# Deformable sampling with four images on adjacent partitions and a margin of two, samples stored by channel, and expert ranking by halves of 400 tokens

**Profile.** One profiled execution on the slowest core, in us unless ns is written; L12 is line 12 of the kernel. 1 busy time (PEld: TensorE's weight loads), 2 busy tenths in 40 slices (PEclk: granted clock), 3 DMA queues, 4 the chain that ended last, 5 costly groups with the idle time before them and its releaser, 6 DMA issues. The chain is left out here.

```text
span 1337.1 us, 26255 instructions
## 1 busy us (share of the span) xinstructions
PE 949.9 (71%) x9931; PEld 763.9 (57%) x9931; DVE 674.8 (50%) x1535; ACT 432.3 (32%) x727; POOL 219.6 (16%) x238
## 2 busy tenths in 40 slices
PE   4837777783666549927898557767775999567594
PEld 1337777521343439816787546556535999555473
DVE  1639999715778343155545234656285111146354
ACT  0148888511333212112434322333210111123132
POOL 0143333101000124213112001011002232110100
PEclk9969999895666569958988758968576899869598
DMA  4324444355000257010000060000051897100000
GB/s 122 80 82 130 130 130 130 101 157 142 1 0 0 62 177 214 25 53 2 2 2 2 1 159 2 3 2 2 1 130 42 193 258 181 34 2 3 0 4 20
DMA packets 66324, 92.96 MB, mean 70 GB/s; under 512 B 18164, under 2 KB 53096, under 8 KB 66224
## 3 DMA queue, kind: packets, MB, share of 16 engines
q1 hardware_dynamic: 60720, 85.85, 23.8%
q0 software_dynamic: 5504, 5.70, 2.1%
HBM read 83.93 MB, written 8.12 MB: 69 GB/s over the span
## 5 line engine op out<-in xcount | busy, mean ns | idle before, releaser
L1745 PE MATMUL ps_rows<-stage_strip,stage_hat_y 128*128 128x168 f32 x800 | 132.1, 319 | 49.6 <-ACT stage_hat_y L1712 49.1
L1745 PEld LDWEIGHTS ps_rows<-stage_strip,stage_hat_y 128*128 128x128 f32 x800 | 122.0, 191 | 59.6 <-issue 29.5
L1776 DVE TENSOR_TENSOR stage_product<-ps_rows,stage_hat_x 128x504 f32<-128x504 f32 (+1 forms) x160 | 83.7, 586 | 20.7 <-PE ps_rows L1745 20.6
L1784 DVE TENSOR_REDUCE stage_samples<-stage_product 128x1680 f32 x40 | 76.1, 1903 | 8.5 <-DVE stage_product L1776 7.1
L2548 DVE TENSOR_TENSOR L_ffnhid<-L_ffnact_gate,L_ffnbank_u 128x300 f32<-128x300 f32 x32 | 15.0, 467 | 117.8 <-ACT L_ffnact_gate L2566 117.8
L1727 POOL TENSOR_TENSOR stage_hat_x<-stage_pos_xT,stage_w_window_x 128x280 f32<-128x280 f32 x80 | 53.5, 692 | 112.7 <-DVE stage_product L1776 110.9
L1707 ACT ACTIVATE stage_hat_y<-stage_hat_y,stage_w_minus_row 128x1280 f32<-128x1280 f32 x40 | 54.5, 1362 | 42.1 <-DMA stage_hat_y<-places_y 41.9
L1550 PE MATMUL ps_conv<-stage_w_offset_w,stage_patches 128*100 128x512 f32 x96 | 44.7, 619 | 17.4 <-DMA stage_patches<-in_patchesT 17.4
L1712 ACT ACTIVATE stage_hat_y<-stage_hat_y 128x1280 f32<-128x1280 f32 x40 | 50.1, 1253 | 0.0
L1135 PE MATMUL L_attnbank_q<-L_attnhT,L_attnwq 97*128 97x200 f32 x192 | 42.6, 367 | 6.6 <-DVE L_attnqT L1298 6.3
L1135 PEld LDWEIGHTS L_attnbank_q<-L_attnhT,L_attnwq 97*128 97x128 f32 x192 | 36.0, 209 | 9.2 <-issue 8.4
(11 more groups left out here) (419 smaller groups left out, 2238.0 us busy)
## 6 DMA issues: line engine op xcount, KB each, us to landing
stage_hat_y<-places_y SPq DMA_DIRECT2D x160, 110.0 KB
L_ffn_win<-in_L_ffn_Win SPq DMA_DIRECT2D x10, 1152.0 KB, 8.8
stage_L_ffn_win<-in_L_ffn_Win SPq DMA_DIRECT2D x6, 1152.0 KB, 9.5
L_ffnranks<-stage_ranks SPq DMA_DIRECT2D x16, 400.0 KB, 5.6
L_ffn_win<-in_L_ffn_Win SPq DMA_DIRECT2D x8, 768.0 KB, 12.3
L_ffn_wout<-in_L_ffn_Wout SPq DMA_DIRECT2D x10, 576.0 KB, 6.2
stage_strip<-in_strips SPq DMA_DIRECT2D x160, 23.5 KB
stage_L_ffn_wout<-in_L_ffn_Wout SPq DMA_DIRECT2D x6, 576.0 KB, 6.7
```

Source lines behind the costliest of these rows:

```text
L1745: mm = nc.tensor.matmul(ps[:, p % 2, h, bank, at * cols:(at + 1) * cols], hat_y[:, p, g, h * P:(h + 1) * P], rhs.rearrange("q j c x -> q ( ...
L1776: last = nc.vector.tensor_tensor(split(product[:, p % 2, h, patches[0] * cols:(patches[-1] + 1) * cols]), split(ps[:, p % 2, h, bank, 0:le ...
L1784: nc.vector.tensor_reduce(into, by_window, AX_X, ALU.add).then_inc(s["summed"], 1)
```

**Old kernel.**

| | before |
|---|---|
| time, median of 3 runs | 1356.49 us (1348.5 to 1362.4) |
| the profiled execution, time and span | 1338.76 us, 1337.1 us |
| mean granted TensorE clock of the span | 0.806 |
| granted clock, 100 to 130 us and 130 to 300 us of the span | 1.00, 0.97 |
| busy: TensorE, VectorE, ScalarE, GpSimd | 949.9, 674.8, 432.3, 219.6 us |
| TensorE, one sampling step's 20 matmuls of 168 columns | 3.25 us |
| ScalarE, second pass over row weights (L1712, 1280 elements) | 1.25 us |
| ScalarE, each of two passes over column weights (L1710, L1714, 560 elements) | 0.65 us |

**Task.**

```python
def _deform_conv(x, offset_w, offset_b, dconv_w):
    off = _conv_offsets(x, offset_w, offset_b)      # a convolution, stride 16
    ...
    py = base_y[None, :, None, :] + dy
    px = base_x[None, None, :, :] + dx
    y0 = jnp.floor(py)
    x0 = jnp.floor(px)
    ...
    sampled = gather(y0i, x0i) * (wy0 * wx0)[..., None] + gather(y0i, x1i) * (wy0 * wx1)[..., None] + gather(y1i, x0i) * (wy1 * wx0)[..., None] + gather(y1i, x1i) * (wy1 * wx1)[..., None]
    Wk = dconv_w.reshape(dconv_w.shape[0], C, K)
    out = jnp.einsum('bhwkc,ock->bohw', sampled, Wk)
    return out
...
def _L2_ffn_ref(hidden_states, gate_weight, Wg, Wu, Wd, Ws_g, Ws_u, Ws_d):
    ...
    scores = jax.nn.sigmoid(x @ gate_weight.T)
    capacity = math.ceil(n / E * TOP_K)
    topk_score, topk_ids = jax.lax.top_k(scores.T, capacity)
    ...
    return y + shared
```

**Patch.** The margin around a patch shrinks from 3 to 2, so a window has 20 rows and 12 columns for 22 and 14. The four images of a tile lie on adjacent partitions, 80 in all, and one transfer brings the places of all four; the matmuls still run over 128 rows, of which those past 80 are cleared once. The clearing of the two buffers moves from the test for distant places into the offsets stage. The products of a step are two instructions for four, one of them over three PSUM banks, and the samples are stored by column half and channel, so that the projection reads 400 adjacent columns. In the ranking, each half of 400 tokens has its own 16 partitions and its own 100 best; the two lists are then merged by comparing one with the other read backwards.

```diff
-MARGIN = 3
+MARGIN = 2
 WINDOW = PATCH + 2 * MARGIN
...
 SLABS = CHANNELS * KPOINTS // P
+ROWS_Y = IMG_PER_TILE * WINDOW
+SAMPLE_BUFFERS = 4
+SPAN = PATCH * (GRID - 1) + HALF_COLS + WINDOW_X
+SLOTS = KHALVES * GRID
+PER_BANK = 512 // (IMG_PER_TILE * CHANNELS * WINDOW_X)
...
     saved = [tw.sem(f"offsets_rel_saved_{p}") for p in range(2)]
+    strip_cleared = tw.sem("strip_cleared")
     B = 2
...
+                nc.gpsimd.memset(k.strip[:], 0.0).then_inc(strip_cleared, 1)
+                pool.wait_ge(strip_cleared, 1)
+                nc.gpsimd.memset(k.hat_y[ROWS_Y // QUAD * QUAD:P], 0.0)
                 tiles(pool, step)
...
-    BUFFERS = 4
+    BUFFERS = SAMPLE_BUFFERS
     sems = {kind: {x: tw.sem(f"{kind}_{x}") for x in names} for kind in (NEAR, FAR)}
...
     cols = IMG_PER_TILE * CHANNELS * WINDOW_X
-    BANKS = (range(0, 3), range(3, GRID))
...
-        eng.wait_ge(loads[kind][what][p], 16 * IMG_PER_TILE // BUFFERS * (i - p + BUFFERS))
+        each = 16 * (IMG_PER_TILE if what == "pixels" else 1)
+        eng.wait_ge(loads[kind][what][p], each // BUFFERS * (i - p + BUFFERS))
     with tw.scratch():
-        hat_y = tw.sb("hat_y", [P, BUFFERS, GRID, KPOINTS])
-        strip = tw.sb("strip", [P, BUFFERS, IMG_PER_TILE, CHANNELS, PADDED])
+        hat_y, strip = k.hat_y, k.strip
         window = strip[:, :, :, :, 0:WINDOW_X]
-        hat_x = tw.sb("hat_x", [P, BUFFERS, KHALVES, GRID * IMG_PER_TILE, WINDOW_X])
-        product = tw.sb("product", [P, 2, KHALVES, GRID * cols])
-        part = tw.sb("part", [P, KHALVES * IMG_PER_TILE * GRID * CHANNELS])
-        moved_places = product[0:TILE_TOKENS].rearrange("q b h n -> q (b h n)")[:, 0:TILES * KPOINTS].rearrange("q (t n) -> q t n", t=TILES)
-        any_far(tw, k, clear=(hat_y, strip))
-        with nc.psum_tensor("ps_rows", [P, 2, KHALVES, 2, 512], F32) as ps, nc.Block() as block:
+        hat_x = tw.sb("hat_x", [P, BUFFERS, SLOTS * IMG_PER_TILE, WINDOW_X])
+        product = tw.sb("product", [P, 2, SLOTS * cols])
+        part = tw.sb("part", [P, KHALVES, CHANNELS, GRID * IMG_PER_TILE])
+        moved_places = product[0:TILE_TOKENS].rearrange("q b n -> q (b n)")[:, 0:TILES * KPOINTS].rearrange("q (t n) -> q t n", t=TILES)
+        any_far(tw, k)
+        with nc.psum_tensor("ps_rows", [P, 2, 4, 512], F32) as ps, nc.Block() as block:
...
                     sp.wait_ge(sems[kind]["rows_in_psum"], n - BUFFERS)
+                    version = 0 if kind == NEAR else wy + 1
+                    places = k.rel_d[version].rearrange("(t j h w) c -> t h j (w c)", t=TILES, j=IMG_PER_TILE, h=GRID)[t][ho]
+                    sp.dma_start(hat_y[0:ROWS_Y, p].rearrange("q w c -> q (w c)"),
+                                 places.unsqueeze(1).to_broadcast([IMG_PER_TILE, WINDOW, GRID * KPOINTS])).then_inc(loads[kind]["places"][p], 16)
                     for j in range(IMG_PER_TILE):
-                        q = slice(QUAD * j, QUAD * j + WINDOW)
-                        version = 0 if kind == NEAR else wy + 1
-                        places = k.rel_d[version].rearrange("(t j h w) c -> t h j (w c)", t=TILES, j=IMG_PER_TILE, h=GRID)[t][ho][j:j + 1, :]
-                        sp.dma_start(hat_y[q, p].rearrange("q w c -> q (w c)"), places.to_broadcast([WINDOW, GRID * KPOINTS])).then_inc(loads[kind]["places"][p], 16)
+                        q = slice(WINDOW * j, WINDOW * (j + 1))
                         if kind == NEAR:
...
                     all_loaded(act, kind, "places", i, p)
-                    y = hat_y[:, p].rearrange("q w c -> q (w c)")
-                    nc.scalar.activation(y, y, ACT.Abs, bias=w["minus_row"][:]).then_inc(s["hat_y_abs"], 1)
+                    y = hat_y[0:ROWS_Y, p].rearrange("q w c -> q (w c)")
+                    nc.scalar.activation(y, y, ACT.Abs, bias=w["minus_row"][0:ROWS_Y, :]).then_inc(s["hat_y_abs"], 1)
                     act.wait_ge(s["hat_x_sub"], n)
-                    x = hat_x[:, p].rearrange("q h w x -> q (h w x)")
+                    x = hat_x[:, p].rearrange("q w x -> q (w x)")
                     nc.scalar.activation(x, x, ACT.Abs).then_inc(s["hat_x_abs"], 1)
...
                         grid = w["window_x"][:, h].unsqueeze(2) if kind == NEAR else w["cover_x"][:, wx, :].unsqueeze(1).unsqueeze(1)
-                        x = nc.gpsimd.tensor_tensor(hat_x[:, p, h].rearrange("q (g j) x -> q g j x", j=IMG_PER_TILE), places.unsqueeze(3).to_broadcast(shape),
+                        x = nc.gpsimd.tensor_tensor(hat_x[:, p, h * GRID * IMG_PER_TILE:(h + 1) * GRID * IMG_PER_TILE, :].rearrange("q (g j) x -> q g j x", j=IMG_PER_TILE), places.unsqueeze(3).to_broadcast(shape),
                                                     grid.to_broadcast(shape), ALU.subtract)
...
                     for h in range(KHALVES):
-                        for bank, patches in enumerate(BANKS):
-                            for at, g in enumerate(patches):
-                                left = PATCH * g + HALF_COLS * h
-                                rhs = strip[:, p, :, :, left:left + WINDOW_X] if kind == NEAR else window[:, p]
-                                mm = nc.tensor.matmul(ps[:, p % 2, h, bank, at * cols:(at + 1) * cols], hat_y[:, p, g, h * P:(h + 1) * P], rhs.rearrange("q j c x -> q (j c) x"), start=True, stop=True)
+                        for g in range(GRID):
+                            bank, at = divmod(h * GRID + g, PER_BANK)
+                            left = PATCH * g + HALF_COLS * h
+                            rhs = strip[:, p, :, :, left:left + WINDOW_X] if kind == NEAR else window[:, p]
+                            mm = nc.tensor.matmul(ps[:, p % 2, bank, at * cols:(at + 1) * cols], hat_y[:, p, g, h * P:(h + 1) * P], rhs.rearrange("q j c x -> q (j c) x"), start=True, stop=True)
                     mm.then_inc(s["rows_in_psum"], 1)
...
                     dve.wait_ge(s["summed"], n - 2)
-                    for h in range(KHALVES):
-                        for bank, patches in enumerate(BANKS):
-                            split = lambda x: x.rearrange("q (w c x) -> q w c x", c=CHANNELS, x=WINDOW_X)
-                            windows = len(patches) * IMG_PER_TILE
-                            weights = hat_x[:, p, h, patches[0] * IMG_PER_TILE:patches[0] * IMG_PER_TILE + windows].unsqueeze(2)
-                            last = nc.vector.tensor_tensor(split(product[:, p % 2, h, patches[0] * cols:(patches[-1] + 1) * cols]),
-                                                           split(ps[:, p % 2, h, bank, 0:len(patches) * cols]),
-                                                           weights.to_broadcast([P, windows, CHANNELS, WINDOW_X]), ALU.mult)
+                    full = SLOTS // PER_BANK
+                    for banks, slots in ((slice(0, full), slice(0, full * PER_BANK)), (slice(full, full + 1), slice(full * PER_BANK, SLOTS))):
+                        n_banks, used = banks.stop - banks.start, (slots.stop - slots.start) // (banks.stop - banks.start)
+                        split = lambda x: x.rearrange("q (b w c x) -> q b w c x", b=n_banks, c=CHANNELS, x=WINDOW_X)
+                        weights = hat_x[:, p, slots.start * IMG_PER_TILE:slots.stop * IMG_PER_TILE].rearrange("q (b w) x -> q b w x", b=n_banks).unsqueeze(3)
+                        last = nc.vector.tensor_tensor(split(product[:, p % 2, slots.start * cols:slots.stop * cols]),
+                                                       ps[:, p % 2, banks, 0:used * cols].rearrange("q b (w c x) -> q b w c x", c=CHANNELS, x=WINDOW_X),
+                                                       weights.to_broadcast([P, n_banks, used * IMG_PER_TILE, CHANNELS, WINDOW_X]), ALU.mult)
                     last.then_inc(s["multiplied"], 1)
                     dve.wait_ge(s["multiplied"], n)
-                    into = k.samples[:, ho * TILES + t, :]
-                    by_window = product[:, p % 2].rearrange("q h (a x) -> q (h a) x", x=WINDOW_X)
+                    into = k.samples[:, :, :, bass.ds((ho * TILES + t) * IMG_PER_TILE * GRID, IMG_PER_TILE * GRID)]
+                    by_window = product[:, p % 2].rearrange("q (h w c x) -> q h w c x", h=KHALVES, c=CHANNELS, x=WINDOW_X)
                     if kind == NEAR:
-                        nc.vector.tensor_reduce(into, by_window, AX_X, ALU.add).then_inc(s["summed"], 1)
+                        nc.vector.tensor_reduce(into.rearrange("q h c w -> q h w c"), by_window, AX_X, ALU.add).then_inc(s["summed"], 1)
                     else:
-                        nc.vector.tensor_reduce(part[:], by_window, AX_X, ALU.add).then_inc(s["summed"], 1)
+                        nc.vector.tensor_reduce(part[:].rearrange("q h c w -> q h w c"), by_window, AX_X, ALU.add).then_inc(s["summed"], 1)
                         dve.wait_ge(s["summed"], n)
...
-def any_far(tw, k, clear):
+def any_far(tw, k):
...
-        @block.gpsimd
-        def _(pool):
-            for buffer in clear:
-                nc.gpsimd.memset(buffer[:], 0.0)
```

(60 more changed lines are left out.)

**Effect.** Faster: a run takes 3.0% less time than it did.

The changed kernel takes 1312.75 us (median of 4 runs, 1309.12 to 1317.59) against 1352.49 us (4 runs, 1345.78 to 1362.4) for the kernel before on the same chip: a ratio of 0.9703, 95% interval 0.9628 to 0.9778. Its profiled execution took 1309.12 us (span 1307.5 us, mean granted clock 0.815). Of the runs further down, one (samples read three elements apart) had two of its four executions, the profiled one among them, over 1.5% above its fastest, so no time of the whole kernel is taken from it.

A forecast was written before the change was run, and what follows sets the result against it. VectorE was taken to bound the sampling loop, with ScalarE next; fills 6, loop 13, projection 16 and ranking 10 sum to 45 us off 1356.5, about 1311 us, range 1292 to 1330 us.

The forecast's parts named there:

- one of four terms: Sampling loop of 40 steps: forecast as a gain of 13 us, beside fills 6, projection 16 and ranking 10.
- The projection: Projection's 48 matmuls: contiguous samples cut each from 0.69 to 0.38 us, the total from 33.29 to about 17 us, 16 less.
- The ranking: Ranking's 13 rounds: passes fall from 0.97 to 0.56 us; 16 us off VectorE, less merging, counted as 10 us.
- TensorE's down projection: Behind the last gate: about 11 us, ending almost with the old ranking, so the ranking's gain was counted as 10 us.
- The merge: After the ranking: merging costs some 2.5 us of the 16 us that VectorE saves.
- The fills: Ahead of the sampling loop: fills of 4.36 and 3.76 us move to GpSimd's idle time in the offsets stage, saving about 6 us.
- The sampling loop: Loop of 40 steps: a step falls from 4.15 to about 3.82 us, 40 x 0.33 = 13 us saved.
- can only help: Sampling loop: one transfer of places for four was said only to help its 13 us gain; no size of its own.
- ScalarE would be the next bound behind VectorE: Sampling loop: VectorE falls to about 3.5 us, ScalarE's passes total 3.77 us and bound a step of about 3.82 us.
- The feared fall of the granted clock in the loop: Sampling loop: thinner TensorE work lowers the clock, steps about 5.6 us, kernel about 1381 us; called unlikely, slower kernel 0.02.

**Why the prediction came out right, with one term wrong.**

The time, 1312.75 us, lies within 2 us of the 1311 us forecast, and that closeness is luck: the sum behind it took 45 us off, the rows show 30, and one of four terms has the wrong sign. The medians are 39.7 us apart; the 10 us between that and the spans is the scatter of single executions, and which stretch they stood in is open. Beside the other runs the kernel before had medians of 1347.09 and 1343.93 us, and with four transfers of places for one a stretch that the edit does not touch, from the first gather to the end, took 326.2 us in the profiled execution, for 313.8 us.

- **The projection, forecast 16 us, got 15.3, the largest part of the gain.** The step was that a matmul instruction of 400 columns would fall from 0.69 to about 0.38 us with contiguous samples. It fell to 0.375 us (18.02 us for 48). With the samples put back in their old places alone the 48 took 33.21 us and the kernel 1329.08 us, so the layout is the cause; with samples read three elements apart the 48 took 26.27 us. The pace follows the distance between neighbouring columns of the operand: 0.375 us at 4 bytes, 0.547 us at 12 and 0.69 us at 48, all at a mean granted clock of 0.90 to 0.95. These means hide two levels: where the clock read 1.00 the three took 0.336, 0.520 and 0.688 us, and in the first 3 to 5 us, at 0.50, they took 0.667, 0.667 and 0.687 us. So at 48 bytes the pace does not follow TensorE's clock, and the agreement of 0.38 with 0.375 owes something to those first microseconds. The Trainium skill, page "Advanced Engine Details and Errata", section "SBUF Cachelines", says that SBUF has lines of 16 bytes and that an access pattern needs at least two hits on a line for full performance; these three times agree in their order, and already 12 bytes, which give fewer than two hits a line, cost 46% more (55% where the clock read 1.00). An estimate by that page's 16 bytes: columns 12 bytes apart touch three lines for every four columns, and 0.520 us is 0.76 of the 0.688 us that a line for every column takes.
- **The ranking, forecast 10 us, got 13.3.** The step was that TensorE's down projection, ending with the old ranking, would take back part of VectorE's 13 to 14 us. It took back almost nothing: the gates sit between VectorE's ranking rounds, so they came 4.1 us apart for 6.6, and the down projection behind the last of them started earlier as well; VectorE's sums that wait for it took 2.40 us for 2.21. The merge took 2.5 us, as forecast, 0.2 us of it a conversion that the kernel before had too. With the ranking over 800 scores put back alone, the time from the copy of the gate's logits to the first gather was 54.9 us for 42.3, and the kernel took 1328.04 us.
- **The fills, forecast 6 us, got 6.0.** Three comparisons of one or two columns took about 4 us beside GpSimd's first fill and take 0.17 us or less without it. No run took this part alone; it is read from the two timelines.
- **The sampling loop, forecast 13 us faster, became 3.5 us slower.** Two steps failed. The first was that one transfer of places for four "can only help". It made the transfer the bound: four packets of 5,120 bytes were under way for 0.79 of the time, 200 ns each, so of 16 DMA engines it used four, and 80 rows on four engines are 4.0 us, before the pixels; ScalarE waited 0.8 us in each step of 4.30 us. Cut into two transfers of two images, the same rows used two engines and the step took 8.27 us (kernel 1477.34 us); cut into four of one image, ten engines, and 4.13 us. The Trainium skill, page "DMA: Bandwidth & Descriptors", section "Why a DMA increments its semaphore by 16 and not by 1", says that a transfer is spread over the largest number of engines up to 16 that divides the outermost dimension of both its sides, and, from the sync engine's queue, on the lowest-numbered ones; the packet counts 4, 2, 10 and, for the 22 rows of before, 11 agree.
- The second failed step was that ScalarE would be the next bound behind VectorE. VectorE did bound the loop before, at 4.15 us from one step's products to the next one's: in 90 us it waited for no other engine. But the sync engine was as full: it issued eight transfers a step, some 0.5 us apart, and waited 0.2 us in 90, and this the forecast left out. With four transfers of places in the changed kernel, where VectorE has only 3.4 us of work, the step still took 4.13 us, the sync engine never waited, and the whole loop took 175.5 us for 181.8 before: 6.3 of the 13 us. With one transfer of pixels for four as well, five issues, the step took 3.93 us, the loop 168.1 us and the kernel 1292.3 us. So the 13 us were there (13.7 us), but only behind two limits on the transfers; ScalarE's passes overlap and fill 3.5 us of the 3.93, not the 3.77 us of their summed lengths.
- The feared fall of the granted clock in the loop did not come: it read 1.00 before and after, with TensorE 63% busy for 77%. It did come with two transfers of two images: with steps of 8.27 us it read 0.71, and a step's matmuls took 4.3 to 5.2 us for 2.7.
- Not forecast and small: normalizing the projection's result with its columns permuted took 1.67 us for 1.10, twice, 1.1 us in all.

The main cause of the measured gain is therefore the projection's contiguous operand (15.3 us) and the shorter ranking (13.3 us), with the moved fills third (6.0 us); the loop, on which most of the edit was spent, gave 3.5 us back, because one transfer of places ran on four DMA engines.

**What to carry to other kernels.**

When transfers are merged, look at the outermost dimension of the new one: count in the trace how many packets are under way at a time, since a low mean DMA share (here 0.32) can hide four engines that hardly rest. Before crediting less work on the engine that bounds a loop with its saving, ask the queue that issues the loads how long it waited: here it was as full as that engine, 95% busy, and held the step at 4.13 us once the work was gone. For a matmul whose operand is gathered from SBUF, compare its time with that of a contiguous one at the same granted clock: here a factor of two lay in the layout at a clock of 1.00, and next to nothing at 0.50.

**What the runs showed of the hardware that was not expected.**

One transfer's engines follow from its shape and not from its size: 400 KB took 4 us or more with four packets under way, and twice that when cut into two transfers, with two. An issue of the sync engine in this loop takes about 0.5 us, so eight of them bound a step at 4.1 us. Operand columns 12 bytes apart already cost TensorE 46% (26.27 us for 18.02), and 48 bytes 84% (33.21 us); with 48 bytes an instruction took 0.69 us at a granted clock of 0.50 and of 1.00 alike.
